# Bulk loads cut into pieces and tied to pairs of gathers, in a recommendation tower on eight cores

## The diff under test

The loads of `W` and `w1` are cut into 8 and 4 pieces instead of 4 and 3. SyncE starts thirteen loads or small sets of them, each behind the landing of two more gathers. Blocks 5, 6 and 9 are turned at the end of the step before the one that first needs them, blocks 7 and 8 within that step, between the sum and the transform. The products of the first layer stand one to a step where four stood in some steps; two more of them go behind the last step, and half of those behind the last sum.

```diff
-W_PARTS = [range(0, 5), range(5, 15), range(15, 35), range(35, NG)]
-W1_PARTS = [range(0, 1), range(1, 3), range(3, 7)]
+W_PARTS = [range(0, 5), range(5, 15), range(15, 22), range(22, 29), range(29, 35), range(35, 42), range(42, 49), range(49, NG)]
+W1_PARTS = [range(0, 1), range(1, 3), range(3, 5), range(5, 7)]
...
-AFTER = (5, 6, 7, 8, 9)
-TURN_STEP = {n: FIRST[n] for n in range(HOT, BLOCKS)}
-TURNED_BEFORE = {step: n for n, step in TURN_STEP.items() if n not in AFTER}
+AFTER = (5, 6, 9)
+TURN_STEP = {n: FIRST[n] - (n in AFTER) for n in range(HOT, BLOCKS)}
+TURNED_BETWEEN = {step: n for n, step in TURN_STEP.items() if n not in AFTER}
...
-LAYER1_AT = {7: [(0, 0)], 9: [(0, 1)], 10: [(1, 0)], 12: [(1, 1)], 15: [(2, 0)], 16: [(2, 1)], 18: [(3, 0), (3, 1)],
-             19: [(0, 2), (0, 3)], 20: [(1, 2), (1, 3)], 21: [(2, 2), (2, 3)], 22: [(3, 2), (3, 3)],
+LAYER1_AT = {7: [(0, 0)], 8: [(0, 1)], 10: [(1, 0)], 12: [(1, 1)], 15: [(2, 0)], 16: [(2, 1)],
+             17: [(0, 2)], 18: [(0, 3)], 19: [(1, 2)], 20: [(1, 3)], 21: [(2, 2)], 22: [(2, 3), (3, 2)], 23: [(3, 3)],
              24: [(4, 2)], 25: [(4, 3)], 26: [(5, 2)], 27: [(5, 3)]}
-PART_STEP = 18
-LATE = range(4, 6)
+PART_STEP = 16
+
+LATE = [(3, 0), (3, 1), (4, 0)], [(4, 1), (5, 0), (5, 1)]
...
+            def after_gathers(n):
+
+                sp.wait_ge(gathered[(n - 1) // ROWS_PER_BLOCK], ((n - 1) % ROWS_PER_BLOCK + 1) * FULL)
...
             load_hot(2)
+
+            after_gathers(2)
             load_hot(3)
+            after_gathers(4)
             load_hot(4)
+            after_gathers(6)
             load_w(0)
             sp.dma_start(ident[:, :], t_ident).then_inc(ident_in, FULL)
+            sp.dma_start(dense[:, :], t_dense).then_inc(dense_in, FULL)
+            after_gathers(8)
             load_w(1)
-
-            sp.dma_start(dense[:, :], t_dense).then_inc(dense_in, FULL)
-            sp.wait_ge(gathered[0], ROWS_PER_BLOCK * FULL)
+            after_gathers(10)
             load_w(2)
+            after_gathers(12)
             load_w1(0)
-            sp.wait_ge(gathered[1], ROWS_PER_BLOCK * FULL)
+            after_gathers(14)
+            load_w(3)
+            after_gathers(16)
+            load_w(4)
+            after_gathers(18)
             load_w1(1)
-            load_w(3)
-            sp.wait_ge(gathered[2], ROWS_PER_BLOCK * FULL)
+            after_gathers(20)
+            load_w(5)
+            after_gathers(22)
+            load_w(6)
+            after_gathers(24)
+            load_w(7)
+            after_gathers(26)
             load_w1(2)
+            after_gathers(28)
+            load_w1(3)
+            after_gathers(30)
             sp.dma_start(w2[:, :, :], t_w2.rearrange("(t p) h -> p t h", p=P)).then_inc(w2_in, FULL)
...
             for step in range(STEPS):
-                if step in TURNED_BEFORE:
-                    turn(TURNED_BEFORE[step])
                 if step >= LAG:
                     sum_pair(step - LAG)
+                if step in TURNED_BETWEEN:
+                    turn(TURNED_BETWEEN[step])
                 transform(step)
                 if step in TURNED_AFTER:
                     turn(TURNED_AFTER[step])
...
-                for k in LATE:
-                    layer1(late, k, m)
+            for k, m in LATE[0]:
+                layer1(late, k, m)
             sum_pair(STEPS - 1)
+            for k, m in LATE[1]:
+                layer1(late, k, m)
             pe.wait_ge(z_kept, ZT)
```

More of the change, by code:

```diff
@@ L107 @@
 assert len(TILE_AT) == ZT and len(set(TURN_STEP.values())) == GATHERED
-LAYER1_AT = {7: [(0, 0)], 9: [(0, 1)], 10: [(1, 0)], 12: [(1, 1)], 15: [(2, 0)], 16: [(2, 1)], 18: [(3, 0), (3, 1)],
-             19: [(0, 2), (0, 3)], 20: [(1, 2), (1, 3)], 21: [(2, 2), (2, 3)], 22: [(3, 2), (3, 3)],
+LAYER1_AT = {7: [(0, 0)], 8: [(0, 1)], 10: [(1, 0)], 12: [(1, 1)], 15: [(2, 0)], 16: [(2, 1)],
+             17: [(0, 2)], 18: [(0, 3)], 19: [(1, 2)], 20: [(1, 3)], 21: [(2, 2)], 22: [(2, 3), (3, 2)], 23: [(3, 3)],
              24: [(4, 2)], 25: [(4, 3)], 26: [(5, 2)], 27: [(5, 3)]}
-PART_STEP = 18
-LATE = range(4, 6)
+PART_STEP = 16
+LATE = [(3, 0), (3, 1), (4, 0)], [(4, 1), (5, 0), (5, 1)]
 for step, products in LAYER1_AT.items():
     assert all(TILE_STEP[k] <= step for k, m in products)
-for n, step in TURN_STEP.items():
-    assert n in AFTER
 STARTS = [min(q for q, pair in enumerate(PAIRS) if any(place_of(g) == (Z, 0) for g in pair)) + LAG for Z in range(1, ZT)]
@@ L392, in layer1_step @@
                     for c, part_tiles in enumerate(W1_PARTS):
-                        if k == part_tiles[0] and m == 0:
+                        if k == part_tiles[0] and m == (2 if k >= LATE[0][0][0] else 0):
                             pe.wait_ge(w1_in[c], FULL)
@@ L532, in _ @@
             for step in range(STEPS):
-                if step in TURNED_BEFORE:
-                    keep_turned(TURNED_BEFORE[step])
                 if TILE_AT.get(step, 0) > 0:
                     keep_z(TILE_AT[step])
-                if step in TURNED_AFTER:
-                    keep_turned(TURNED_AFTER[step])
+                if step in TURN_STEP.values():
+                    keep_turned(HOT + list(TURN_STEP.values()).index(step))
                 if step == PART_STEP:
```

## The program it belongs to

```python
e = jnp.stack([tbl_0[ids[:, 0]], ..., tbl_39[ids[:, 39]]], axis=1)      # (2048, 40, 32)
iidx, jidx = jnp.triu_indices(40, k=1)
z = jnp.einsum('bpd,pde,bpe->bp', e[:, iidx, :], bilinear_matrices, e[:, jidx, :])
h = jnp.concatenate([z, dense_ctx], axis=1)                             # (2048, 796)
h = jnp.maximum(h @ W_top1 + b_top1, 0.0)
h = jnp.maximum(h @ W_top2 + b_top2, 0.0)
y = h @ W_top3
```

## Where the time went without the edit

| | before |
|---|---|
| time, median of 2 runs | 139.81 us (138.61 to 141.01) |
| profiled execution, its own time | 138.61 us |
| its span on the slowest core (others from 130.1) | 136.8 us |
| TensorE busy | 117.5 us (86%) |
| VectorE busy | 86.3 us (63%) |
| ScalarE busy | 25.1 us (18%) |
| GpSimd busy | 40.2 us (29%) |
| bytes moved by DMA | 10.48 MB |

### Profiler output for the unedited kernel

One profiled execution on the slowest core, in us unless ns is written; L12 is line 12 of the kernel. 1 busy time (PEld: TensorE's weight loads), 2 busy tenths in 40 slices (PEclk: granted clock), 3 DMA queues, 4 the chain that ended last, 5 costly groups with the idle time before them and its releaser, 6 DMA issues.

```text
span 136.8 us, 2721 instructions; the slowest of 8 cores (130.1 to 136.8 us)
## 1 busy us (share of the span) xinstructions
PE 117.5 (86%) x1170; PEld 73.8 (54%) x1170; DVE 86.3 (63%) x99; ACT 25.1 (18%) x39; POOL 40.2 (29%) x44
## 2 busy tenths in 40 slices
PE   6999996987748788989988799619999989999894
PEld 5877685767325344554544555316555555557580
DVE  2152979898258799867688598606197749884000
ACT  3564853560200000020001101002001011000242
POOL 2404009444034435054425053444554100000000
PEclk9999999999999999999999999975799999999999
DMA  4799960006700013910024910000000000000000
GB/s 31 216 294 326 295 226 10 5 10 198 269 10 10 10 11 84 442 33 5 10 9 69 388 28 5 10 10 10 14 5 5 10 5 0 0 5 0 0 0 0
DMA packets 4880, 10.48 MB, mean 77 GB/s; under 512 B 1373, under 2 KB 2822, under 8 KB 4614
## 3 DMA queue, kind: packets, MB, share of 16 engines
q1 hardware_dynamic: 3396, 9.64, 22.1%
q0 software_dynamic: 1280, 0.66, 3.7%
q10 hardware_dynamic: 194, 0.03, 0.2%
HBM read 10.32 MB, written 0.00 MB: 75 GB/s over the span
## 4 chain that ended last, share of the span: by engine, by line
DMA 47%; PE 30%; POOL 13%; issue 7%; DVE 1%; ACT 1%
DMA E<-in_tbl,idx 46%; POOL E L284 13%; PE z_ps L381 8%; PE t_ps L367 7%; PE x_ps L387 7%; PE t_ps L468 3%; PE t_ps L387 2%; PE z_ps L347 1%; DMA idx<-in_ids 1%; DVE prod L606 1%; PE z_ps L473 1%; PE t_ps L454 1%; ACT z L485 0%; ACT X L481 0%; ACT y L549 0%
## 5 line engine op out<-in xcount | busy, mean ns | idle before, releaser
L606 DVE TENSOR_TENSOR prod<-t_ps,X 128x1024 f32<-128x1024 f32 x45 | 53.4, 1221 | 24.5 <-ACT X L481 12.3
L284 POOL DMA_INDIRECT E<-in_tbl,idx x40 | 40.0, 1001 | 66.1 <-DMA E<-in_tbl,idx 57.7
L367 PE MATMUL t_ps<-X,W 32*128 32x256 f32 x420 | 32.0, 405 | 6.4 <-DVE prod L606 4.1
L381 PE MATMUL z_ps<-prod,picks 128*32 128x256 f32 x420 | 30.3, 393 | 2.4 <-ACT X L481 2.3
L367 PEld LDWEIGHTS t_ps<-X,W 32*128 32x128 f32 x420 | 20.4, 187 | 19.6 <-issue 11.2
L381 PEld LDWEIGHTS z_ps<-prod,picks 128*32 128x32 f32 x420 | 11.9, 110 | 16.2 <-issue 9.7
L387 PE MATMUL x_ps<-z,w 128*128 128x256 f32 x44 | 14.5, 435 | 0.0
L560 DVE TENSOR_SCALAR one_hot<-quotients,cols 128x512 fp32r<-128x512 f32 x26 | 11.4, 492 | 4.1 <-ACT quotients L504 4.0
L328 PE MATMUL t_ps<-one_hot,heads 128*128 128x256 f32 x36 | 9.3, 296 | 2.6 <-issue 1.6
L577 DVE SCALAR_TENSOR_TENSOR picked<-ways,cols,t_ps 128x512 f32<-128x512 f16 x10 | 7.4, 743 | 5.7 <-PE t_ps L322 3.9
L481 ACT ACTIVATE X<-z_ps 128x256 f32<-128x256 f32 x5 | 1.9, 383 | 49.0 <-PE z_ps L347 49.0
(11 more groups left out here) (40 smaller groups left out, 59.1 us busy)
## 6 DMA issues: line engine op xcount, KB each, us to landing
W<-in_w SPq DMA_DIRECT2D x2, 1280.0 KB, 7.8
prod<-in_hot SPq DMA_DIRECT2D x3, 768.0 KB, 10.8
hot<-in_hot SPq DMA_DIRECT2D x2, 512.0 KB, 6.3
w<-in_w SPq DMA_DIRECT2D x2, 512.0 KB, 5.1
w<-in_w SPq DMA_DIRECT2D x1, 1024.0 KB, 5.5
E<-in_tbl,idx POOLq DMA_INDIRECT x40
W<-in_w SPq DMA_DIRECT2D x1, 640.0 KB, 13.5
W<-in_w SPq DMA_DIRECT2D x1, 320.0 KB, 12.8
```

The source lines that it names most:

```text
L284: pool.indirect_dma_start(out=E[:, e, bt, s * EMB:(s + 1) * EMB], out_offset=None, in_=tables[f], in_offset=bass.IndirectOffsetOnAxis(ap=i ...
L367: last = pe.matmul(t_ps[:, bank_of(q, a), h, :], W[rows, g, :], X[rows, GROUPS[g][1], :], start=True, stop=True)
L381: last = pe.matmul(z_ps[a * EMB:(a + 1) * EMB, 0, :], pick[:, EMB - PER - PER * k:2 * EMB - PER - PER * k], prod[:, q % PROD_RING, a, h, : ...
L606: nc.vector.tensor_tensor(product[:, 2 * part:2 * part + 2, :, :], t_ps[:, slot:slot + 2, :, :], target, ALU.mult).then_inc(multiplied, 1)
```

## A guess before measuring

Bound by the gather chain to the fourth gathered block, then VectorE's multiplies. Minus 5.2, 2.5 and 2.6 us, plus 1 us for earlier steps and perhaps a microsecond at step 22: about minus 8 to 9 us, 131.0 us, range 127.0 to 136.5 us.

## Measured

The kernel now needs 3.6% less time.

| | before | after |
|---|---|---|
| time, median | 140.07 us (12 runs, from 138.61) | 135.23 us (13 runs, from 133.79) |
| ratio to before | | 0.9643, 95% interval 0.9586 to 0.9699 |
| profiled execution, its own time | 138.61 us | 135.2 us |
| its span on the slowest core (others from) | 136.8 us (130.1) | 133.4 us (128.0) |
| TensorE busy | 117.5 us | 118.1 us |

The account below looks back on a forecast made before the run.

Parts of the forecast that it names:

- The forecast step on the gathers: Gather chain up to the fourth gathered block: a third of some 24 us of collisions goes, block lands near 83 us.
- Bound by VectorE behind the fourth block: After the chain of gathers up to the fourth gathered block, VectorE's multiplies were taken to bound the kernel.
- Step 18, minus 5.2 us: VectorE ahead of step 18, idle 5.67 us before: with the fourth block early it waits for nothing, minus 5.2 us.
- Turning a block a step ahead, minus 2.5 us over five blocks: Gap of 1.61 us at each of five gathered blocks: an earlier turn saves perhaps 0.5 us each, minus 2.5 us.
- The gap of step 19, minus 2.6 us: Gap of 2.97 us at step 19, put to four layer-one products and half-sum eviction, shrinks to 0.35 us: minus 2.6 us.
- The last block: Last gathered block lands near 98 us and may be awaited for a microsecond at step 22.
- The tail stays: The kernel's tail was claimed to stay as it was, with no gain or loss.

## Afterwards

### Why the prediction was right in direction and too large in size

The forecast was 131.0 us, within 127.0 to 136.5 us, faster by 8 to 9 us; measured were 135.23 us, 4.8 us less than before. The time lies near the upper end of the range, inside it by the width of the range more than by its terms. The early gathers came as forecast; what follows from them was sized too large or put down to the wrong cause, and a loss at the start had no term.

*What made the kernel faster.* The main cause is that the gathers land earlier because the bulk loads come in pieces between them. The change also puts the loads of the last two small tables behind gathers. Alone, without this gate on the two small tables, the pieces brought the kernel to 135.73 us (ratio 0.9652, where the whole change has 0.9643; with the gate they took 138.8 us, without an interval); TensorE's new order of turns and products alone, with the old loads, made it slower, 141.61 us (1.014). On top of early gathers the order does help: the whole change without that gate took 133.88 us (no interval), and from VectorE's multiply in step 7 of the 28 steps to that in step 27, a stretch with all steps that first need a gathered block, the shortest of the eight cores takes 56.6 us with the new order and 59.8 us with the pieces alone.

The forecast step on the gathers held: the fourth gathered block was to land near 83 us, and GpSimd goes on to the next pair at 82.6 us in the mean of the cores (90.0 us before). The wait of GpSimd for gathers fell from 57.7 to 52.1 us on the slowest cores, from 56.2 to 49.2 us in the mean. Nineteen waits of the 1.6 us that a pair alone takes would be 31 us, an estimate, so most collisions are still there, as the forecast had it. Whether it is the size of the pieces or the moment of their issue that helps was not tried apart.

The Trainium skill says in "DMA: Bandwidth & Descriptors", "Queues, rings and completion order", that each DMA engine takes turns between the queues that have work, a packet at a time; by that rule a gather's packets wait in turn with a load's. The trace agrees so far that a pair of gathers took 5.74 us beside two loads issued just ahead of it, at 72.5 and 72.9 us, and 2.41 us alone; the turns themselves no run here shows.

*Bound by VectorE behind the fourth block.* This step failed. The chain that ended last in the kernel before is almost all TensorE from the turn of that block at 91.87 us on, and in the changed kernel TensorE has 78% of the whole chain and VectorE 11%. What is taken off VectorE's path and stays in TensorE's line is won only in part.

*Step 18, minus 5.2 us.* The forecast let all of VectorE's wait ahead of step 18 go, the first step to need the fourth gathered block. The gap fell by 4.4 us on the slowest core of each kernel, from 5.67 to 1.28 us; the turn of the block is what is left. In the mean of the eight cores, multiply 17 to multiply 18 fell only from 5.8 to 3.2 us: the sum was read from one core, and on three of the others the distance had been 3.6 us already. In the changed kernel another core sets the end, one that lost its time earlier (20.4 us from step 0 to step 7, where the shortest core takes 18.5 us).

*Turning a block a step ahead, minus 2.5 us over five blocks.* The change turns (transposes) three of the five blocks a step ahead and two within their step. In the trace the term was somewhat too large, and the time does not resolve it. With the old turns put back the kernel took 135.96 us, 0.7 us more (ratio 0.9742 against 0.9643, the intervals overlap). The shortest core then takes 58.4 us from step 7 to step 27 instead of 56.6 us, 1.8 us more; there the gaps ahead of the five steps are 0.3 to 0.8 us longer each (1.61 against 1.28 us at step 8). The turn still stands in TensorE's line, and TensorE is as much the pace of a step as VectorE. The chain of the changed kernel around the turns of the first, second and fourth gathered block, in steps 7, 10 and 18 (start us, duration us, what):

```profile
58.13 1.14 PE t_ps L388 x14
59.27 0.64 PE z_ps L368 x4
59.91 0.43 PE x_ps L408 x2
60.34 0.13 issue
60.48 1.07 PE z_ps L402 x16
61.55 1.08 PE t_ps L388 x16
...
68.06 0.75 PE z_ps L368 x4
68.82 0.02 issue
68.84 0.39 ACT X L505
69.23 0.14 issue
69.37 0.89 PE z_ps L402 x13
...
90.92 0.64 PE z_ps L368 x4
```

In the first stretch transform, turn (L368), a product, sum and the next transform follow each other with 0.13 us of break, 3.4 us from transform to transform where VectorE's two multiplies need 2.4 us. In the second the sum even waits for ScalarE to copy the turned block out, and TensorE loses 0.5 us more. Moving the turn ahead takes the copy off VectorE's path and puts the turn onto the next sum's.

*The gap of step 19, minus 2.6 us.* The forecast put this gap down to products of the first layer and the eviction of the half sums that fall together there. The gap did shrink, from 2.97 to 1.27 us on the slowest cores, but that cause was wrong: on core 0 of the kernel before, with the same products and the same eviction, the gap is 0.25 us, and with the pieces alone and the old products it is 0.25 us on six of eight cores. On the slowest core before, TensorE idled 3.57 us for the gathers ahead of step 18 and then ran slower. Its chain behind the turn (start us, duration us, what):

```profile
93.09 1.71 PE x_ps L387 x4
94.80 1.86 PE z_ps L381 x14
96.66 1.46 PE t_ps L367 x16
98.12 1.06 PE x_ps L387 x4
99.18 1.00 PE z_ps L381 x16
100.18 1.12 PE t_ps L367 x16
```

and the busy times of that stretch by engine, where PEclk is the granted clock:

```profile
core 6: us, PE busy (x) PEld busy (x) DVE busy (x) ACT busy (x) POOL busy (x), PEclk, DMA share, GB/s
90.00:100.00 10.00, 8.13 (x58) 4.74 (x58) 3.48 (x3) 0.98 (x2) 4.18 (x5) 0.66 0.06 10
```

Products, sum and transform take 5.0 us behind the wait and 3.2 us in the next step. The granted clock of 90 to 100 us was 0.66 to 0.83 on four of eight cores before, the four with gaps over 5 us ahead of step 18; it is 1.00 on all eight after, and with the pieces alone too. So the early gathers took away most of this gap with the other one. Spreading the products is worth less: a gap of 0.78 us with two products in a step is 0.35 us with one, at steps 20 to 22. With the products of before put back the kernel took 135.93 us, not resolved from 135.23 us, and the shortest core takes 57.5 instead of 56.6 us from step 7 to step 27.

*The last block.* That it might be awaited for a microsecond did not come true in the changed kernel: no gather is in its chain. With the two small tables loaded at once TensorE is earlier, and three of eight cores wait for that block.

*"The tail stays", and nothing said of the start.* The tail did stay: 14.4 us from the last step's multiply to the end before, 14.7 us after, in the mean. The missing term is the start. The forecast counted thirteen pieces; the diff has fifteen gated starts, and the first two are the loads of the last two small tables, put behind the second and fourth gather; the front of the kernel needs the first of them earlier. ScalarE waited 2.45 us for it on one core, TensorE idled 2.20 us and then ran at half clock for part of 20 to 30 us on four of eight cores, and the first multiply slipped from 37.2 to 39.3 us in the mean, to 40.8 us on three cores. With those two loads issued at once and all else as changed, the kernel took 133.88 us (no interval; 1.35 us less by the medians) and the first multiply came at 37.4 us. The gate bought nothing for that price: the gathers landed as early without it (82.2 us).

The Trainium skill says in "TensorE: Matmul & The Clock Gate", "Part 1: The HAM clock gate (the "warmup" mystery)", that the throttled state is the default and activity releases it. The trace agrees: the granted clock of that stretch was 0.66 behind the idle time and 1.00 without it.

### What to carry to other kernels

Bulk loads that share the DMA engines with a chain of small dependent transfers can be cut and dealt out one per link of that chain; but each load needs a check of who consumes it first, because a load held back by a foreign chain moves that consumer. Order on a compute engine (turning ahead, spreading products) pays only once the transfers it was arranged around no longer bind: alone it made the kernel 1.4% slower here, and behind early gathers it took 3.2 us off the stretch from step 7 to step 27 on the shortest core. A gap that follows a long wait can be the clock's and not that of the work in front of it: compare it with a core that did not wait. Size a stall by all cores, not by the slowest one, when the time is that of the slowest.

### What was not expected of the hardware

A late load cost more than its wait. On core 6 of the changed kernel TensorE idled 2.20 us; the first multiply was 3.3 us later than before (40.8 against 37.5 us), and the granted clock of the following stretch was 0.66 where it had been 1.00. The four cores with that clock had idled 1.55 to 2.23 us in one piece at this place, the four that kept 1.00 at most 1.31 us. A second drop of the clock, in 40 to 50 us, appears on seven of eight cores after, on two of eight before, and on two to six in the experiments with pieces, though the program of steps 1 to 4 is the same in all of them. In the kernel before core 4, one of the two, takes 21.8 us from step 0 to step 7, where four cores at full clock take 17.9 us. Idle time does not tell the cores apart there: core 4 fell behind 1.23 us of it, and core 0 kept its clock behind the same 1.23 us. What decides it is left open.
